# Two planes' low halves shifted by one pair of DMAs, and the fourth plane's high steps taken earlier

## The diff under test

For strip A, the low halves of planes 1 and 2 are moved by one pair of DMAs (each of two planes) in place of two pairs, after the low halves of both are ready. Both planes' steps then wait for the one semaphore. On TensorE, the six high steps of plane 3 of strip A stand ahead of the three low steps of plane 1; before, they stood behind them. Strip B's transfers and order stay.

```diff
@@ -255,6 +255,9 @@
         SHIFT_DMA = 16 * 2
         N_PARAM_DMA = 4
 
+
+        LOW_GROUPS = (((0,), (1, 2), (3,)), ((0,), (1,), (2,), (3,)))
+
         WARM_UP = 14
         TAP_BLOCKS = [(q, row) for q in range(4) for row in range(2) if 0 <= row + 2 - q < 3]
 
@@ -274,6 +277,10 @@
 
             planes = [n for n in range(GROUPS) if s == B or n not in BY_ACT]
             return it * len(planes) + planes.index(g) + 1
+
+        def low_group(s, g):
+
+            return next(group for group in LOW_GROUPS[s] if g in group)
 
         def load_x(queue, s):
             for g in range(GROUPS):
@@ -295,12 +302,13 @@
                 sp.dma_start(r_odd[0:64, g, 0:e, :], r_even[64:128, g, 0:e, :]).then_inc(r_by_dma[g], 16)
                 sp.dma_start(r_odd[64:128, g, 0:e - 1, :], r_even[0:64, g, 1:e, :]).then_inc(r_by_dma[g], 16)
 
-            def shift_low(it, s, g):
+            def shift_low(it, s, group):
                 a, e = H_CUT[s], H_CUT[s + 1]
-                sp.wait_ge(lo_ready[s], nth(it, g))
-                sp.dma_start(h_odd[64:128, g, 1, a:e, :], h_even[0:64, g, 1, a:e, :]).then_inc(lo_shifted[s][g], 16)
-                sp.dma_start(h_odd[0:64, g, 1, a + 1:e + 1, :], h_even[64:128, g, 1, a:e, :])\
-                    .then_inc(lo_shifted[s][g], 16)
+                planes, signal = slice(group[0], group[-1] + 1), lo_shifted[s][group[0]]
+                sp.wait_ge(lo_ready[s], nth(it, group[-1]))
+                sp.dma_start(h_odd[64:128, planes, 1, a:e, :], h_even[0:64, planes, 1, a:e, :]).then_inc(signal, 16)
+                sp.dma_start(h_odd[0:64, planes, 1, a + 1:e + 1, :], h_even[64:128, planes, 1, a:e, :])\
+                    .then_inc(signal, 16)
 
             sp.wait_ge(r_cleared, 1)
             for it in range(N_ITER):
@@ -310,8 +318,8 @@
                     sp.dma_start(x_res[:, :, :, :], x_phases[:, :, :, :]).then_inc(x_res_in, 16)
                 if it < LAST:
                     for s in range(STRIPS):
-                        for g in range(GROUPS):
-                            shift_low(it, s, g)
+                        for group in LOW_GROUPS[s]:
+                            shift_low(it, s, group)
 
 
             def store(planes, dram, s, ready, count, signal):
@@ -432,7 +440,7 @@
 
             def transposed_low(it, s, g):
                 if it > 0:
-                    pe.wait_ge(lo_shifted[s][g], it * SHIFT_DMA)
+                    pe.wait_ge(lo_shifted[s][low_group(s, g)[0]], it * SHIFT_DMA)
                 transposed_steps(it, s, g, range(HIGH_STEPS, len(TRANSPOSED_STEPS))).then_inc(recon_done[s], 1)
 
             def transposed_first(s, g):
@@ -530,8 +538,8 @@
                     transposed_high(it, A, 1)
                     transposed_low(it, A, 0)
                     transposed_high(it, A, 2)
+                    transposed_high(it, A, 3)
                     transposed_low(it, A, 1)
-                    transposed_high(it, A, 3)
                     transposed_low(it, A, 2)
                     transposed_low(it, A, 3)
                     for g in range(GROUPS):
```

## The computation

```python
def body(i, h):
    recon = conv_transpose2d(h, w, padding, groups)   # x is (8, 96, 56, 56), w is (96, 24, 3, 3)
    ratio = x / (recon + EPS)
    h = h * conv2d(ratio, w, padding, groups)
    h = h / (h.sum(axis=1, keepdims=True) + EPS)
    return h
h = lax.fori_loop(0, 25, body, h0)
x = x + h
# then: layernorm over channels, gelu(n @ w1 + b1) @ w2 + b2, added to x
```

## Where the time went without the edit

| what | value |
|---|---|
| time, median of 3 (lowest, highest) | 918.18 us (916.77, 918.87) |
| time of the profiled execution | 919.54 us |
| span of its slowest core; range over the cores | 917.8 us; 910.3 to 917.8 us |
| granted TensorE clock, by core | 0.987 to 0.990 of full speed |
| TensorE busy | 863.0 us (94%) |
| VectorE, ScalarE, GpSimd busy | 685.6, 568.0, 487.3 us (75%, 62%, 53%) |
| TensorE at line 420 (transposed steps) idle for a DMA into h_odd | 20.6 us in 32 waits, longest 1.5 us |

### Its profile

The page is one execution under the profiler, slowest core; times in us unless marked ns, Lnnn a source line. Parts: engine busy times, 40 slices in busy tenths (PEclk is TensorE's granted clock), DMA queues, the critical chain, the costliest instruction groups (busy, mean ns, idle before and its releaser), DMA issues.

```text
span 917.8 us, 17106 instructions; the slowest of 8 cores (910.3 to 917.8 us)
## 1 busy us (share of the span) xinstructions
PE 863.0 (94%) x6536; PEld 419.1 (46%) x6536; DVE 685.6 (75%) x1328; ACT 568.0 (62%) x1064; POOL 487.3 (53%) x512
## 2 busy tenths in 40 slices
PE   7789999999999999999999999999999999999678
PEld 4435444444544544454454445444445444444234
DVE  6868777877977887797787778778778777876631
ACT  3737566756856765675675667568567656755252
POOL 2246556655755665575565566557556656754000
PEclk9999999999999999999999999999999999999799
DMA  4033112212211311221131122123113112212142
GB/s 115 9 96 73 44 39 63 56 37 53 67 40 39 73 47 41 58 64 38 44 73 44 38 63 55 37 54 71 35 40 73 47 40 59 55 40 51 71 151 77
DMA packets 58626, 52.12 MB, mean 57 GB/s; under 512 B 16208, under 2 KB 58288, under 8 KB 58416
## 3 DMA queue, kind: packets, MB, share of 16 engines
q1 hardware_dynamic: 52320, 48.32, 21.3%
q10 hardware_dynamic: 6224, 2.71, 1.2%
HBM read 6.63 MB, written 4.42 MB: 12 GB/s over the span
## 4 chain that ended last, share of the span: by engine, by line
PE 64%; DMA 9%; POOL 8%; DVE 7%; SPq 6%; ACT 3%; issue 2%; POOLq 0%; DVEq 0%
PE ps L461 34%; PE ps L420 21%; DMA h_odd<-h_even 7%; POOL h_even L372 6%; SPq L301 4%; PE ps L406 3%; PE ps L470 2%; SPq L302 2%; POOL usum L367 2%; DVE h L907 2%; DVE h L924 2%; DVE ps L921 1%; DVE ps L920 1%; PE ps L582 1%; DMA xn<-in_x_shifted_dram 1%
## 5 line engine op out<-in xcount | busy, mean ns | idle before, releaser
L461 PE MATMUL ps<-r_even,wt_c 128*64 128x392 f32 x1200 | 405.4, 493 | 5.6 <-ACT r_odd L670 3.7
L461 PE MATMUL ps<-r_odd,wt_c 128*64 128x392 f32 x1200 | 405.5, 493 | 0.0
L420 PE MATMUL ps<-h_odd,wt_t 128*64 128x392 f16 (+1 forms) x1728 | 325.7, 345 | 20.9 <-DMA h_odd<-h_even 20.6
L420 PE MATMUL ps<-h_even,wt_t 128*64 128x392 f16 (+1 forms) x1728 | 325.7, 345 | 0.0
L356 POOL TENSOR_TENSOR xseed<-xn,seed 128x392 f32<-128x392 f32 (+1 forms) x200 | 214.9, 1091 | 110.3 <-ACT seed L660 99.6
L420 PEld LDWEIGHTS ps<-h_odd,wt_t 128*64 128x64 f16 x1728 | 183.7, 109 | 156.9 <-DMA h_odd<-h_even 40.4
L461 PEld LDWEIGHTS ps<-r_even,wt_c 128*64 128x64 f32 x1200 | 162.9, 136 | 195.1 <-issue 184.6
L372 POOL TENSOR_TENSOR h_even<-h,h_even 128x392 f16<-128x392 f32 x192 | 167.9, 890 | 62.1 <-ACT h_even L680 61.6
L907 DVE TENSOR_TENSOR h<-h,ps 128x392 f32<-128x392 f32 x192 | 105.4, 560 | 111.5 <-PE ps L461 110.8
L420 PEld LDWEIGHTS ps<-h_even,wt_t 128*64 128x64 f16 x1728 | 183.7, 109 | 0.2
L461 PEld LDWEIGHTS ps<-r_odd,wt_c 128*64 128x64 f32 x1200 | 162.8, 136 | 32.2 <-issue 32.2
(11 more groups left out here) (80 smaller groups left out, 581.7 us busy)
## 6 DMA issues: line engine op xcount, KB each, us to landing
h_odd<-h_even SPq DMA_DIRECT2D x384, 52.5 KB, 2.0
r_odd<-r_even SPq DMA_DIRECT2D x100, 101.5 KB, 2.1
r_odd<-r_even SPq DMA_DIRECT2D x100, 87.0 KB, 2.2
x_res<-in_x_phases_dram SPq DMA_DIRECT2D x1, 1568.0 KB, 7.8
y_scratch<-h SPq DMA_DIRECT2D x2, 784.0 KB, 7.5
n_scratch<-xn SPq DMA_DIRECT2D x2, 784.0 KB, 5.1
m_n<-n_scratch SPq DMA_DIRECT2D x8, 147.0 KB
m_y<-y_scratch SPq DMA_DIRECT2D x8, 147.0 KB
```

The lines of the kernel that those rows point to most:

```text
L420: last = pe.matmul(dst[tile:tile + 64], wt_t[:, w_part, g, kx, :, :] .rearrange("p a b -> p (a b)"), src[:, g, h_part, a:e, col:col + W], ...
L461: last = pe.matmul(dst[tile:tile + 64], wt_c[:, g, kx, :, :].rearrange("p a b -> p (a b)"), src[:, g, a:e, kx:kx + W], start=kx == 0, stop ...
```

## Measured

Run time went down by 0.55%.

The kernel took 912.82 us (median of 4, 912.21 to 916.28) against 917.74 us for the kernel before beside it (median of 4, 916.77 to 918.87). The ratio is 0.9945, 95% interval 0.9927 to 0.9963: faster, by 4.9 us where 11.5 were forecast. Medians in this document are of all executions; ratios leave out those in which one die ran at a lower clock.

The account below looks back on a forecast made before the run. TensorE (94% busy) was taken to bound the kernel, standing still before strip A's last low steps. A gain of 0.48 us a round by 24 rounds made 11.5 us, so 906.7 us was forecast, range 900 to 914.

Parts of the forecast that it names:

- Where TensorE waits: TensorE stands still each round before strip A's last low steps; it would reach plane 3's 1.0 us earlier.
- the long issue: SyncE's first issue for strip A's plane 3 takes 1.35 us; falling into the double pair, it leaves 0.5 us gain.
- The prediction's own way to a slower kernel: Long issue moves to strip B's first pair, double pair lands late; 0.2 us a round lost, about 923 us (slower: 0.08).
- the sum: Expected gain over the whole round, 0.25 to 0.75 us, 0.48 in the middle; by 24 rounds 11.5 us.
- Strip B as the next wait: Strip B's first low half lands near 434.6 us; TensorE would ask for it 0.25 us before.
- The slack before the float32 convolution: Strip B's plane 0 convolution starts 0.85 us after ScalarE's copy ends, the most a round can give.
- The size of the double transfer: Strip A's double pair, about r_odd's 101.5 KB, lands in 2.1 us, near 430.9, before TensorE asks near 431.6.

## Looking back

### Why the prediction was wrong in its size

**The main cause.** The change gave 4.9 us of the 11.5 forecast because most of the wait that it was to remove did not come from the number of DMA issues. TensorE's program is fetched in packets of 16,384 bytes through the same DMA engines, two in a round. Such a packet can hold up one sixteenth of a transfer in flight with it: of the 32 landing updates of one double pair (two DMAs of two planes each), 31 came by 430.16 us and the last at 432.08, with a packet in flight from 429.24 to 430.88. The change does not remove the packet; it moves the wait to another transfer. In rounds with no packet among strip A's low transfers, TensorE spent 6.37 us on strip A's transposed steps in the kernel before, not 7.17, and the change takes only 0.23 us more off. The times say the same: with the packets shifted by 24 matmuls ahead of the work whose result nothing uses, the kernel before took 0.9887 of its time (0.9859 to 0.9914) without any of the change, and the kernel after 0.9883 (0.9853 to 0.9913). With no packet among strip A's low transfers, a round takes 31.77 us without the change and 31.79 with it: no gain is left that the runs can tell from zero.

**Where TensorE waits.** The prediction said that TensorE stands still ahead of strip A's last low steps in each round and that this wait bounds it. That was right: strip A's transposed steps took 7.17 us a round in the kernel before, and 6.14 in the kernel after with no packet among their transfers.

**The failed step: the long issue and the landings.** The prediction took an issue of 1.35 us, where others take 0.60, as a cost of its own, put every landing at about 2.1 us, and said that 0.5 us a round would be left if the long issue fell into the double pair. But an issue of over 1.0 us comes with a packet (149 of 149 before), and transfers in flight at that moment can land up to 2 us late. In the round that was read after the change, the double pair's second transfer was issued 2.34 us behind the round's first issue and awaited at 5.3. A packet that starts at 3 to 4.2 us hits it, in 63 of 184 rounds. There a round took 32.54 us, against 32.42 before: a loss of 0.12 us where a gain of half a microsecond was forecast. (The prediction's own way to a slower kernel had the double pair land a good microsecond late, and in these rounds it does; it gave as the reason the number of its pieces, and without a packet it lands in 2.3 us.) Where the packet fell at 1.5 to 3 us the round gained 0.45 us, as forecast; at over 4.2 us, 0.30; at under 1.5 us, 0.16. The mean is 0.17 us a round where the sum had 0.48, and that is the term that was mis-sized. That the time of 912.82 us still lies within the range of 900 to 914 does not bear the mechanism out, as the range knew nothing of the packets.

**Strip B as the next wait.** The prediction said that strip B's first low half would be waited for, for 0.25 us. That was right: in rounds with no packet among strip A's low transfers, 0.24 us came back there. But the prediction took it off a gain of 1.0 us in strip A, and in those rounds the change gained 0.23 us (6.37 to 6.14), so nothing is left.

**The slack before the float32 convolution.** It was put at 0.85 us, as the most a round can give. Rounds with no packet among strip A's low transfers take 31.77 us (31.79 with the change), 0.67 below the 32.44 of before. The bound held, and the floor is set earlier, by strip B's first low half, which lands 7.4 us behind the round's first step in both kernels.

**The size of the double transfer, and the order.** Forecast at about 2.1 us, it lands in 2.3 us (105.0 KB) when no packet is in flight, which is before TensorE asks for it. The two parts need each other: with the double pair alone the kernel took 1.0109 of the time of before (1.0074 to 1.0144), since plane 3's six high steps then stand behind the wait; with the new order of the steps alone it took 0.9992 (0.9980 to 1.0005).

**What the trace of before could have told.** The landings were in it: in the round that was read, the second issue of plane 2 landed after 2.83 us and the first of plane 3 after 2.76, where most others took 2.0; and the queue list had 51 packets of instructions on queue 8, about two in a round.

The Trainium skill, Runtime: NRT & Kernel Launch, section Instruction fetch mechanics, says that an engine's instructions come in blocks of 16 KiB, 256 instructions, over a DMA queue, and that crossing a block's border is "mostly hidden". The size and the count agree with this trace (packets of 16,384 bytes, 13,072 instructions in 51 of them). For other transfers it is not hidden here: rounds with no such packet among strip A's low transfers took 31.77 us, against 32.44 before. Here the measurement decides.

The Trainium skill, DMA: Bandwidth & Descriptors, section Queues, rings and completion order, says that each of the 16 DMA engines takes turns between its queues, a whole packet at a time; its section Why a DMA increments its semaphore by 16 and not by 1 says that each engine adds its own share of the count. By these rules a 16 KB packet delays one share of sixteen. The trace agrees: of one transfer of 52.5 KB, 15 updates came by 430.73 us and the sixteenth at 432.25.

What stays open: by which path the packet also makes SyncE's issue long (1.35 and 1.88 us against 0.60) was not tried, nor why most transfers with a packet in flight (521 of 757 before) still land within 2.7 us. That the packets are TensorE's is shown by their count and by their shift with its program's length. The 8 KB packets of queue 14 were not tested by themselves; the landings over 2.7 us go with the 16 KB packets, 549 of 550, while only 11 of the 237 before had one of queue 14 in flight.

### What to carry to other kernels

Before pricing a wait for a DMA, look at what else is in the queues at that moment: an issue or a landing that is longer than its neighbours' is a symptom, and its cause may stay when the transfers are rearranged. In a long unrolled program the instruction fetch of the busiest engine is periodic traffic with a place in the loop, and any edit that changes the number of instructions ahead of the loop moves it; a 1% effect may be only that, so test a change at a second placement. And look for the next landing behind a wait, as it may give all of the gain back.

### What the runs showed of the hardware

- A 16,384-byte instruction packet took 0.9 to 2.2 us in the DMA engines (median 1.1 in the kernel before), and a transfer of 52.5 or 105.0 KB in flight with it landed in up to 3.8 us (before) and 4.3 us (after), where 2.0 and 2.3 are usual. Of the transfers with one in flight, 236 of 757 took over 2.7 us (before); of the others, 1 of 2,315.
- All 149 issues of SyncE over 1.0 us in the kernel before overlap such a packet; undisturbed ones take 0.60 us.
- 24 matmuls of 128 columns ahead of the loop, whose result nothing uses, made the kernel before faster by 1.1% (0.9887, 0.9859 to 0.9914); 64 of 32 columns took 21.77 us at a mean granted clock of 0.64.
- Twice the bytes in one transfer (105.0 against 52.5 KB) cost 0.3 us of landing, and an issue took 0.62 us against 0.60.
